# Three of eight sine products of the values made on GpSimd by a tangent, and zero products dropped

## The edit

For tiles 1, 3 and 6 the sine product is no longer made by VectorE from the value bank. GpSimd makes it from the cosine product in `vcv`, times the tangent of the token's angle. VectorE makes the tangent once (a reciprocal and a product on 128 x 2). The value banks of tiles 1 and 3 are free for tiles 5 and 7 once ScalarE has copied them. The zero products between the keys are gone. `keys_values` waits for GpSimd's last product too.

```diff
+        tangent = sb("tangent", [P, NH])
+        BY_TANGENT = (1, 3, 6)
@@ gpsimd
+                if v is v5:
+                    for t in BY_TANGENT:
+                        pool_e.wait_ge(a5.sem, a5[f"vc{t}"])
+                        pool_e.wait_ge(v5.sem, v5["tan"])
+                        nc.gpsimd.tensor_tensor(out=vcv[:, t, :, :, D:2 * D], in0=vcv[:, t, :, :, 0:D],
+                                                in1=tangent[:, t // B:t // B + 1].unsqueeze(2).unsqueeze(3)
+                                                .broadcast_to([P, HG, 4, D]), op=ALU.mult)\
+                            .then_inc(g0.sem, g0.step(f"vs{t}"))
+                    before = (g0, f"vs{BY_TANGENT[-1]}")
@@ vector
             squares(v5, 1)
             mean_square(v5, 1)
+            angles = c["cs"].rearrange("p (h a) -> p h a", a=2)
+            nv.reciprocal(tangent[:], angles[:, :, 0]).then_inc(v5.sem, v5.step("cos"))
+            dve.wait_ge(v5.sem, v5["cos"])
+            nv.tensor_tensor(out=tangent[:], in0=angles[:, :, 1], in1=tangent[:], op=ALU.mult).then_inc(v5.sem, v5.step("tan"))
@@
                                         op0=ALU.min, op1=ALU.max).then_inc(v5.sem, v5.step(f"fk{t}"))
+                if t in BY_TANGENT:
+                    continue
                 dve.wait_ge(a5.sem, a5[f"vc{t}"])
                 nv.tensor_scalar(vcv[:, t, :, :, D:2 * D], ps[:, VBANK(t), :].rearrange("p (g r n) -> p g r n", g=HG, r=4),
@@ tensor
+            def freed_by(feature, t):
+
+                if feature == "vs" and t in BY_TANGENT:
+                    pe.wait_ge(a5.sem, a5[f"vc{t}"])
+                else:
+                    pe.wait_ge(v5.sem, v5[f"{feature}{t}"])
+
             for first, second in ((4, 5), (6, 7)):
-                for name, bank, w, freed, spares in (("k", KBANK, WK, "fk", 4 if first == 4 else 2), ("v", VBANK, WV, "vs", 0)):
-                    pe.wait_ge(v5.sem, v5[f"{freed}{first - 4}"])
+                for name, bank, w, freed in (("k", KBANK, WK, "fk"), ("v", VBANK, WV, "vs")):
+                    freed_by(freed, first - 4)
                     tile_biases([first], bank, w, stop=False)
-                    for _ in range(spares):
-                        mm(ps[:, bank(first), :], spare[:, 0:P], spare[:], start=False, stop=False)
-                    pe.wait_ge(v5.sem, v5[f"{freed}{second - 4}"])
+                    freed_by(freed, second - 4)
                     tile_biases([second], bank, w, stop=False)
                     tile_products(name, (first, second), bank, w, start=False)
@@
             queries(0)
             pe.wait_ge(v5.sem, v5[f"vs{T - 1}"])
+            pe.wait_ge(g0.sem, g0[f"vs{BY_TANGENT[-1]}"])
             keys_values(0)
```

More of the change, by code:

```diff
@@ L281, in hybrid @@
                    + " rstd1 rstd2 ones rstd30 rstd31 gated rstd40 rstd41 "
-                   "rstd50 rstd51")
+                   + " ".join(f"vs{t}" for t in BY_TANGENT) + " rstd50 rstd51")
         d_rows = sem("index_rows_stored")
@@ L333, in hybrid @@
         t4 = Steps(sem("tensor_moe"), "turn0 turn1 experts0 experts1 sum")
-        v5 = Steps(sem("vector_linear"), "sum0 cen0 sq0 var0 sum1 cen1 ln0 sq1 var1 cs0 cs1 ln1 "
-                   + " ".join(f"fk{t} vs{t}" for t in range(T)) + " fq0 fq1 fq2 fq3 bias headz heads ks0 ksb0 fq4 fq5 fq6 fq7 ks1 ksb1 "
+        v5 = Steps(sem("vector_linear"), "sum0 cen0 sq0 var0 sum1 cen1 ln0 sq1 var1 cos tan cs0 cs1 ln1 "
+                   + " ".join(f"fk{t}" if t in BY_TANGENT else f"fk{t} vs{t}" for t in range(T)) + " fq0 fq1 fq2 fq3 bias headz heads ks0 ksb0 fq4 fq5 fq6 fq7 ks1 ksb1 "
                    + "dcs deps dinv "
@@ L635, in _ @@
             nc.gpsimd.memset(ones[:], 1.0).then_inc(g0.sem, g0.step("ones"))
-            for name, v, before in (("rstd3", v4, (g0, "ones")), ("rstd4", v5, (g0, "gated")), ("rstd5", v6, (g0, "rstd41"))):
+            for name, v, before in (("rstd3", v4, (g0, "ones")), ("rstd4", v5, (g0, "gated")), ("rstd5", v6, (g0, f"vs{BY_TANGENT[-1]}"))):
                 for half in range(2):
```

## What the kernel has to compute

```python
q = (x @ wq_w.T + wq_b); k = (x @ wk_w.T + wk_b); v = (x @ wv_w.T + wv_b)
q = elu(q) + 1.0
k = elu(k) + 1.0
pos = 1.57 * arange(s) / s
q_cos, q_sin = q * cos(pos), q * sin(pos)
k_cos, k_sin = k * cos(pos), k * sin(pos)
kv_cos = einsum('bshx,bshz->bhxz', k_cos, v)
kv_sin = einsum('bshx,bshz->bhxz', k_sin, v)
qkv = einsum('bshx,bhxz->bshz', q_cos, kv_cos) + einsum('bshx,bhxz->bshz', q_sin, kv_sin)
denom = 1.0 / (q_cos . k_cos.sum(s) + q_sin . k_sin.sum(s) + 1e-05)
out = (qkv * denom) @ dense_w.T + dense_b
```

## Where the time went without the edit

| what | us |
|---|---|
| time, median of 2 runs (204.37 to 204.66) | 204.51 |
| time of the profiled execution | 203.89 |
| its span | 201.9 |
| TensorE busy (matmuls) | 178.6 (88%) |
| VectorE busy | 150.1 (74%) |
| ScalarE busy | 97.4 (48%) |
| GpSimd busy | 41.1 (20%) |

### Its profile

How to read it: one execution, slowest core, us unless ns; L and a number is a source line. 1 busy time by engine, 2 the same in 40 slices (tenths; PEclk the granted TensorE clock), 3 DMA queues, 4 the chain that set the end, 5 groups by cost and what they waited for, 6 DMA issues and landing times.

```text
span 201.9 us, 6972 instructions
## 1 busy us (share of the span) xinstructions
PE 178.6 (88%) x3058; PEld 132.1 (65%) x3066; DVE 150.1 (74%) x332; ACT 97.4 (48%) x236; POOL 41.1 (20%) x43
## 2 busy tenths in 40 slices
PE   7999989899988999979798898688996969898994
PEld 2677749899987998954244785235354738665872
DVE  2788999789999999999787166596499848737201
ACT  2752998688879689413203460110599510026100
POOL 5871000004513522550100301232100000110000
PEclk9999999999999999999999999979999999999999
DMA  6940254556446440000034330000210091000000
GB/s 194 295 130 2 59 194 130 190 160 198 150 147 193 127 143 3 4 4 0 9 102 107 112 89 28 0 3 7 77 46 3 5 210 18 0 0 3 3 0 26
DMA packets 9202, 16.02 MB, mean 79 GB/s; under 512 B 2536, under 2 KB 3912, under 8 KB 9044
## 3 DMA queue, kind: packets, MB, share of 16 engines
q1 hardware_dynamic: 9028, 15.28, 25.1%
q10 hardware_dynamic: 144, 0.30, 0.4%
HBM read 15.15 MB, written 0.42 MB: 77 GB/s over the span
## 4 chain that ended last, share of the span: by engine, by line
PE 47%; DVE 36%; issue 7%; ACT 6%; DMA 2%; POOL 1%; DVEq 0%; POOLq 0%
PE ps L1567 44%; DVE onehot L1092 7%; DVE dots L1113 4%; DVE arena L445 4%; DVE arena L1464 3%; DVE arena L1461 2%; DMA cst<-in_cst 2%; DVE dots L1119 1%; POOL rstd L595 1%; ACT arena L741 1%; ACT onehot L861 1%; DVE w4p L452 1%; ACT table L657 1%; DVE logit L1125 1%; DVE att L1137 1%
## 5 line engine op out<-in xcount | busy, mean ns | idle before, releaser
L1567 PE MATMUL ps<-table,onehot 128*128 128x64 bf16 x1728 | 52.5, 194 | 4.3 <-issue 2.6
L1567 PEld LDWEIGHTS ps<-table,onehot 128*128 128x128 bf16 x1728 | 51.2, 98 | 5.7 <-issue 4.9
L1567 PE MATMUL ps<-spare 128*128 128x512 bf16 x109 | 32.8, 427 | 5.7 <-DVE rexp L1386 2.3
L464 POOL TENSOR_TENSOR arena<-arena,w4p 128x1152 f32<-128x1152 f32 (+1 forms) x8 | 18.7, 2333 | 55.3 <-DVE w4p L452 54.1
L741 ACT ACTIVATE arena<-ps 128x512 f32<-128x512 f32 (+1 forms) x40 | 21.3, 552 | 10.7 <-PE ps L1567 10.5
L1567 PEld LDWEIGHTS ps<-spare 128*128 128x128 bf16 x117 | 10.8, 107 | 21.4 <-issue 7.3
L1567 PE MATMUL ps<-arena 128*32 128x66 f32 (+6 forms) x388 | 20.9, 255 | 1.3 <-DVE arena L1464 1.2
L595 POOL TENSOR_TENSOR rstd<-lvar,cst 128x4 f32<-128x4 f32 (+1 forms) x7 | 7.8, 1109 | 63.8 <-DVE lvar L961 52.5
L657 ACT ACTIVATE arena<-ps 128x512 f32<-128x512 f32 (+4 forms) x17 | 7.3, 465 | 28.0 <-PE ps L1567 25.7
L1567 PEld LDWEIGHTS ps<-arena 128*32 128x32 f32 (+3 forms) x388 | 17.1, 131 | 5.1 <-issue 1.6
L1092 DVE TENSOR_SCALAR onehot<-indexb,cst 128x2304 bf16<-128x2304 bf16 (+1 forms) x24 | 17.1, 746 | 0.0
(11 more groups left out here) (282 smaller groups left out, 307.8 us busy)
## 6 DMA issues: line engine op xcount, KB each, us to landing
indexb<-index_rows SPq DMA_DIRECT2D x20, 288.0 KB, 3.4
stu_fq<-index_rows SPq DMA_DIRECT2D x8, 288.0 KB, 3.4
arena<-in_toep SPq DMA_DIRECT2D x2, 514.0 KB, 5.8
l<-in_l SPq DMA_DIRECT2D x1, 646.5 KB
stu_fq<-in_stu SPq DMA_DIRECT2D x1, 560.0 KB, 3.7
onehot<-in_l3w SPq DMA_DIRECT2D x1, 512.0 KB
table<-stu_mixed SPq DMA_DIRECT2D x4, 128.0 KB, 2.3
l<-in_l SPq DMA_DIRECT2D x1, 384.0 KB, 5.9
```

The source lines that it names most:

```text
L464: return engine.tensor_tensor(out=values_of(u).rearrange(order, n=4, d=HC)[:, ds], in0=samples(u, 1).rearrange("p m (d n) -> p d m n", n=4 ...
L1567: return nc.tensor.matmul(out_ap, lhsT, rhs, start=start, stop=stop)
```

## On the chip

New time over old: 1.0114, so slower.

| what | before | after |
|---|---|---|
| time, median (us) | 204.33 (10 runs) | 206.71 (11 runs) |
| ratio to before, 95% interval | | 1.0114 (1.0073 to 1.0154) |
| span of the trace shown (us) | 201.9 | 202.9 |
| mean granted clock of TensorE in it | 0.991 | 0.972 |
| first cosine copy to keys times values (us) | 10.32 | 11.39 |

A forecast was written before the change was run, and what follows sets the result against it. VectorE was taken to set the end of the linear-attention stage, with ScalarE close behind. 204.5 minus 0.9 gives 203.6 us; the time was put at 203.7 us, 203.0 to 204.8 in 8 cases of 10.

The forecast's parts named there:

- the zero products stood in TensorE's waits: Linear-attention stage, TensorE: the six dropped zero products stood in its waits, so dropping them gains little; no figure given.
- the unlikely case: TensorE's clock falls without zero products: some three microseconds of dense products at half clock would give about 206 us.
- the gain of moving three sine products: Linear-attention stage: three sine products of about 0.66 us leave VectorE, 2.0 us in all; about 0.9 us is gained.
- ScalarE as the next limit: Linear-attention stage: with three products gone ScalarE sets the pace, 0.571 us a pass; its last cosine copy ends near 153.4.
- GpSimd's product at 1.0 us: Linear-attention stage: GpSimd's sine product, half the size of its 1.91 us gating product, takes by estimate 1.0 us.
- its last one ahead of VectorE's last: GpSimd's last sine product follows the copy of tile 6 and ends near 153.4, ahead of VectorE's last near 154.1.
- the two tangent operations at no cost: Ahead of the linear-attention stage: the two small operations fall into VectorE's wait for the normalisation power and cost nothing.

## Review

### Why the prediction was wrong

**The main cause.** The kernel became slower because the change dropped six products with zeros that TensorE had run between its keys, most of them while it waited for VectorE. Without them TensorE paused 1.30 us, and about 2 us after the pause its granted clock fell from 1.00 to 0.50 and stayed there for 10.2 us, through the rest of the key and value products and nearly all of the first half of the keys-times-values products. With the six put back and GpSimd's sine products kept, the kernel took 202.84 us, 0.7% under the 204.05 us of the kernel before; with the six dropped from the kernel before and nothing else changed it took 206.77 us, 1.1% over it, which is the changed kernel's own excess.

**The step that failed** is the sentence that the zero products stood in TensorE's waits, so that dropping them gains little. It priced them only by the time that they took, put them at about nothing in the sum, and left the clock to the unlikely case. The four of the first pair did stand in a wait, 1.04 us of it; the two of the second pair, in the trace of before, ended 0.3 us after the key feature ahead of which they stood (149.61 against 149.28). What the six were worth was the clock, some 2.5 us. The fall of the clock was named as the strongest way to a longer time, with about 206 us; the measured 206.71 us is that case, and the stretch at half clock was 10.2 us long, not the three or so assumed.

**What half clock costs here.** The 128 products of the first two head groups took 3.39 us after, of which the last part was at full clock again, against 2.05 us with the zero products back, where the clock stayed at full level in this stage. ScalarE's copy of tile 6 stood 1.45 us for TensorE, against 0.12 us in the kernel before (151.74 to 151.86). Together with what follows, the way from ScalarE's first cosine copy to the last VectorE step was 56.58 us after, 54.48 before and 54.02 with the zero products back, one execution each: dropping the zero products cost 2.56 us, and GpSimd's part gave 0.46. Dropped with all sine products left on VectorE, they cost nearly the same, 2.44 us (56.92 against 54.48).

The two levels are what the Trainium skill, page "TensorE: Matmul & The Clock Gate", section "What's actually happening", describes: a gate that passes half of the pulses or all of them, and activity of the engine releases it. The traces shown here agree: microseconds at 0.50 and at 1.00, and values between only where the change falls inside the microsecond (0.63, 0.75). The same section says that what the gate goes by is not aligned to the kernel's start, so that the point of change varies between runs. The kernel that had the first four zero products only is in keeping with that, as its ten runs had mean clocks from 0.958 to 0.992; no run here tests it.

**Right in kind, too large: the gain of moving three sine products.** The forecast was 0.9 us, with ScalarE as the next limit at 0.571 us a pass. With the six zero products back and the clock held, the stage became 0.46 us shorter. ScalarE kept that pace up to tile 6, whose value copy came 7.16 us behind the first one, exactly as in the kernel before and 0.3 us later than by ScalarE's pace. TensorE made it wait: its two zero products ahead of the second pair of keys ended 0.53 us after the key feature that these keys needed. The limit behind VectorE was read from the pace of ScalarE alone; TensorE's order stood in the way as well. The trace of before had shown it: there the copies of tiles 6 and 7, at 151.86 and 153.01 us, were already 0.3 us behind the pace read from the passes ahead of them. The timed gain, 0.7% (0.5 to 0.9), is 1.0 to 1.9 us and so more than the trace shows in the stage. A part of it goes with the mean clock, which was full in two of the four runs, but in only two of the 13 of before. At the same mean clock of 0.992 the gain is about 1.0 us (203.02 and 203.27 us, against a median of 204.17 in nine runs of before); at full clock, with two runs each, there is none (202.54 and 202.67 against 202.00 and 202.44). So the runs show that GpSimd's part does no harm; how much it gains stays open.

**Right:** GpSimd's product at 1.0 us (1.04 measured), its last one ahead of VectorE's last (153.73 against 154.57), and the two tangent operations at no cost: VectorE's wait for the normalisation power behind them was 0.56 us in the changed kernel where it had been 0.89. Nor did GpSimd's reads slow VectorE: the key features, which read one operand from SBUF and one from PSUM, took 0.69 us with a GpSimd product beside them, where they had taken 0.67 to 0.69 us before. That is what the Trainium skill, page "SBUF — State Buffer", section "Who interferes with whom", states for a VectorE instruction with at most one SBUF input, outside the modes that use two ports: it does not contend with GpSimd.

### What to carry to other kernels

Products with zeros that fill TensorE's waits may be what holds its clock: price them by what the clock costs in the stage behind them, not by their own time, and look at the granted clock by the microsecond with and without them. Where one engine is relieved, look for the next limit on all engines in their order of work, not on the one that stands closest. When a change has two parts that act by different means, run each alone; here one part gave at most 0.7% and the other took more than that.

### What the runs showed of the hardware

In the three traces without the first four zero products TensorE paused 1.30 us, and the granted clock fell 1.9 to 2.5 us after the pause, when TensorE was busy again. That the pause makes the fall is not shown: with the four back and the last two left out the clock fell in the traced execution although TensorE had stood no longer than 0.33 us at a time in the 5 us ahead. In all four traces it then stayed at half for 10.2 us; in the changed kernel TensorE was busy nearly all through these, first mostly with products on 32 rows, then with those of keys and values. In the expert layer of the kernel before, where the clock fell behind a pause of 2.28 us and 16 products with zeros on 128 rows ran, it was back after about 3.4 us (133.3 to 136.8 us). There it falls in some executions and not in others: behind the same pause of 2.28 us those 16 products took 5.31 us in the trace of before and 3.63 us, at full clock, in the trace of after shown here.
